# The feed-forward tail: rounding to bf16 on ScalarE, smaller scale steps, alternating down-projection banks

## The edit

In the feed-forward tail ScalarE, not GpSimd, now turns the rounded inputs of all eight tiles into bf16 (`input_to_bf16`, without the minimum with 127), and ScalarE also computes the two weight scales of tiles 0 to 2. The product on VectorE takes the up scale in the same instruction, so that `inner_scale` has two small steps and not three. The down projection alternates between banks 2 and 3 for all tiles and waits for the output before last. VectorE copies the second half of the last tile's turned rows. A one-column `Silu` on ScalarE stands ahead of the waits for the end of the scan. In the lists of ScalarE, VectorE and GpSimd some steps of the last tiles change places. In the diff "..." stands where lines are left out.

```diff
         f_nmean = sb("f_nmean", [P, NT_ACT])
+        f_warm = sb("f_warm", [P, 1])
         C_M2, C_CL2, C_INV2, C_A, C_OUT = range(5)
...
         f_xn, f_max, f_cl = sem("f_xn", POOL), sem("f_max", DVE), sem("f_cl", DVE)
-        f_inv, f_sgs = sem("f_inv", DVE), sem("f_sgs", DVE)
-        f_hi_ready, f_hq = sem("f_hi_ready", POOL), sem("f_hq", POOL)
+        f_inv, f_sgs = sem("f_inv", DVE), sem("f_sgs", ACTE)
+        f_hi_ready, f_hq = sem("f_hi_ready", POOL), sem("f_hq", ACTE)
         f_hqt, f_hqt_sb = sem("f_hqt", PE), sem("f_hqt_sb", ACTE)
...
         f_gu_ready, f_cl2, f_inv2 = sem("f_gu_ready", DVE), sem("f_cl2", DVE), sem("f_inv2", DVE)
-        f_a, f_os, f_gi_ready = sem("f_a", DVE), sem("f_os", POOL), sem("f_gi_ready", ACTE)
+        f_os, f_gi_ready = sem("f_os", POOL), sem("f_gi_ready", ACTE)
         f_gq, f_gqt, f_gqt_sb = sem("f_gq", DVE), sem("f_gqt", PE), sem("f_gqt_sb", ACTE)
+        f_last_half = sem("f_last_half", DVE)
         f_down, f_out = sem("f_down", PE), sem("f_out", DVE)
...
         def f_down_ps(t):
-            return bank(3 if t % 2 and t > 2 else 2)[:, 0:D]
+            return bank(2 + t % 2)[:, 0:D]
...
                     pe.wait_ge(yz_sb, count(NG * GT))
-                if t == 3:
+                if t == 1:
                     pe.wait_ge(x2_ready, count(NT))
-                pe.wait_ge(f_out, count(t if t < 3 else t - 1))
+                if t > 1:
+                    pe.wait_ge(f_out, count(t - 1))
                 for n, cols in enumerate(inner_parts(t)):
-                    pe.wait_ge(f_gqt_sb, count(t + 1 + n))
+                    if n:
+                        pe.wait_ge(f_last_half, count(1))
+                    else:
+                        pe.wait_ge(f_gqt_sb, count(t + 1))
                     for j in range(cols.start // P, cols.stop // P):
...
                 act.wait_ge(f_inv, count(t + 1))
+                act.activation(f_s[t][:, C_SG:C_SG + 2], wmean[:, 0:2], ACT.Copy, scale=f_s[t][:, C_CL:C_CL + 1]
+                               ).then_inc(f_sgs, 1)
                 act.wait_ge(f_hq, count(t - 1))
...
                 act.activation(yz[:, tt % 2], bank(k), ACT.Copy).then_inc(yz_sb, 1)
+
+            def input_to_bf16(t):
+
+                if t < NT_ACT:
+                    act.wait_ge(f_hi_act, count(t + 1))
+                else:
+                    act.wait_ge(f_hi_ready, count(t - NT_ACT + 1))
+                act.wait_ge(f_hqt, count(t - 1))
+                act.activation(f_hqb[t % 2], f_hi[t % 2], ACT.Copy, bias=-MAGIC).then_inc(f_hq, 1)
...
             round_input(0)
-            slot(15)
+            half_slot(15, 0)
+            input_to_bf16(0)
+            half_slot(15, 1)
             round_input(1)
             copy_input(0, SPARE_BANK)
+            input_to_bf16(1)
             copy_input(1, SPARE_BANK)
...
-                act.wait_ge(f_a, count(t + 1))
+                act.wait_ge(f_inv2, count(t + 1))
                 act.wait_ge(f_gq, count(t - 1))
...
                     act.activation(f_gi[t % 2][:, cols], f_gu[t % 2][:, cols], ACT.Copy,
-                                   scale=f_s2[t][:, C_A:C_A + 1], bias=MAGIC).then_inc(f_gi_ready, 1)
+                                   scale=f_s2[t][:, C_INV2:C_INV2 + 1], bias=MAGIC).then_inc(f_gi_ready, 1)
...
                 act.wait_ge(f_down, count(t - 1))
-                for n, cols in enumerate(inner_parts(t)):
+                for n, cols in enumerate(inner_parts(t)[0:1]):
                     act.wait_ge(f_gqt, count(t + 1 + n))
...
+            act.activation(f_warm[:], eps[:], ACT.Silu).then_inc(passed, 1)
             act.wait_ge(y_seed, count(NG * NC))
...
             silu_gate(1)
+            input_to_bf16(2)
             round_inner(0)
...
             copy_yz(1, 1, 2)
+            input_to_bf16(3)
             round_inner(1)
+            copy_input(3, 4)
             round_inner(2)
-            copy_input(3, 4)
             copy_yz(1, 2, 2)
...
             copy_inner(1)
+            input_to_bf16(4)
             round_inner(3)
             copy_input(4, 4)
+            input_to_bf16(5)
             silu_gate(4)
...
             silu_gate(5)
+            input_to_bf16(6)
             round_inner(4)
             copy_input(6, 4)
+            input_to_bf16(7)
             silu_gate(6)
...
             copy_inner(5)
+            round_inner(7)
             copy_inner(6)
-            round_inner(7)
             copy_inner(7)
...
                 dve.reciprocal(col(C_INV), col(C_CL)).then_inc(f_inv, 1)
-                if t < NT_ACT:
-                    dve.tensor_scalar(col(C_SG, 2), wmean[:, 0:2], col(C_CL), None, ALU.mult).then_inc(f_sgs, 1)
...
                 dve.wait_ge(f_gi_ready, count(t - 1))
-                dve.tensor_tensor(f_gu[t % 2], bank(0, 2), f_sg[t % 2], ALU.mult).then_inc(f_gu_ready, 1)
+                dve.wait_ge(*weights_scaled(t))
+                dve.scalar_tensor_tensor(f_gu[t % 2], bank(0, 2), f_s[t][:, C_SU:C_SU + 1], f_sg[t % 2], ALU.mult, ALU.mult
+                                         ).then_inc(f_gu_ready, 1)
...
-                s2, up_scale = f_s2[t], f_s[t][:, C_SU:C_SU + 1]
-
-                def col(c):
-                    return s2[:, c:c + 1]
-
+                s2 = f_s2[t]
                 dve.wait_ge(f_max2, count(t + 1))
-                dve.wait_ge(*weights_scaled(t))
-                dve.tensor_scalar(col(C_CL2), col(C_M2), up_scale, EPS, ALU.mult, ALU.max).then_inc(f_cl2, 1)
+                dve.tensor_scalar(s2[:, C_CL2:C_CL2 + 1], s2[:, C_M2:C_M2 + 1], EPS, 1.0 / 127.0, ALU.max, ALU.mult
+                                  ).then_inc(f_cl2, 1)
                 dve.wait_ge(f_cl2, count(t + 1))
-                dve.reciprocal(col(C_INV2), col(C_CL2)).then_inc(f_inv2, 1)
-                dve.wait_ge(f_inv2, count(t + 1))
-                dve.tensor_scalar(col(C_A), col(C_INV2), up_scale, 127.0, ALU.mult, ALU.mult).then_inc(f_a, 1)
+                dve.reciprocal(s2[:, C_INV2:C_INV2 + 1], s2[:, C_CL2:C_CL2 + 1]).then_inc(f_inv2, 1)
...
                                       ).then_inc(f_gq, 1)
+
+            def copy_last_half():
+
+                t = NT - 1
+                cols = inner_parts(t)[1]
+                dve.wait_ge(f_gqt, count(t + 2))
+                dve.wait_ge(f_down, count(t - 1))
+                dve.tensor_copy(f_gqtb[t % 2].rearrange("p k t -> p (k t)")[:, cols], f_inner(1)[:, cols]
+                                ).then_inc(f_last_half, 1)
...
             ffn_statistics(6)
+            ffn_statistics(7)
             inner_to_bf16(3)
             output(0)
-            ffn_statistics(7)
             input_scale(6)
...
             product(7)
-            inner_to_bf16(6)
             largest(7)
             inner_scale(7)
+            inner_to_bf16(6)
             output(4)
+            inner_to_bf16(7)
             output(5)
-            inner_to_bf16(7)
+            copy_last_half()
             output(6)
...
-            def input_to_bf16(t):
-
-                pool.wait_ge(f_hqt, count(t - 1))
-                pool.tensor_scalar(f_hqb[t % 2], f_hi[t % 2], MAGIC, 127.0, ALU.subtract, ALU.min).then_inc(f_hq, 1)
-
             def scale_weights_of(t):
...
                 pool.wait_ge(f_cl2, count(t + 1))
-                pool.tensor_scalar(s2[:, C_OUT:C_OUT + 1], s2[:, C_CL2:C_CL2 + 1], wmean[:, 2:3], 1.0 / 127.0, ALU.mult,
+                pool.tensor_scalar(s2[:, C_OUT:C_OUT + 1], s2[:, C_CL2:C_CL2 + 1], wmean[:, 2:3], 1.0, ALU.mult,
                                    ALU.mult).then_inc(f_os, 1)
-
-            def rounded_to_bf16(t):
-
-                if t == 0:
-                    pool.wait_ge(delta_ready, count(NG * NC))
-                pool.wait_ge(f_hi_act, count(t + 1))
-                input_to_bf16(t)
...
                                    ).then_inc(f_hi_ready, 1)
-                pool.wait_ge(f_hi_ready, count(t - NT_ACT + 1))
-                input_to_bf16(t)
...
                     offset_input((48, 50, 60).index(hu))
-                if hu in (54, 56):
-                    rounded_to_bf16((54, 56).index(hu))
             weigh(NHU - 1)
-            rounded_to_bf16(2)
             normal_input(3)
...
             scale_weights_of(5)
-            scale_output(3)
             normal_input(6)
             normal_input(7)
+            scale_output(3)
             round_input(6)
```

## The program it belongs to

```python
def _act_quant(x):
    scale = 127.0 / jnp.clip(jnp.max(jnp.abs(x), axis=-1, keepdims=True), 1e-05)
    xq = jnp.clip(jnp.round(x * scale), -128.0, 127.0) / scale
    return x + jax.lax.stop_gradient(xq - x)

def _bitlinear(x, w):
    return jnp.einsum('bsi,oi->bso', _act_quant(x), _weight_quant(w))
...
gate = jax.nn.silu(_bitlinear(x, w_gate))          # 256 -> 1024
up = _bitlinear(x, w_up)                           # 256 -> 1024
return _bitlinear(gate * up, w_down)               # 1024 -> 256
...
x = x + _L0_xattn_ref(_layernorm(x, axis=-1), ctx_1024, mask_BxS2_bk0, ...)
x = x + _L0_attn_ref(_layernorm(x, axis=-1), ...)
x = x + _L0_ffn_ref(_layernorm(x, axis=-1), ...)
```

## Baseline

| what | value |
|---|---|
| median of three runs | 411.49 us |
| the profiled execution | 410.35 us |
| its span | 408.5 us |
| busy share PE, DVE, ACT, POOL | 88%, 85%, 68%, 70% |
| span slices 370 to 380 us: busy PE, DVE, ACT, POOL | 8.38, 7.89, 5.70, 8.10 us |
| 380 to 390 us | 6.80, 7.53, 5.90, 8.36 us, TensorE clock 0.84 |
| 390 to 400 us | 8.11, 8.32, 6.51, 0.65 us, TensorE clock 0.82 |

### Its profile

How to read it: one execution, slowest core, us unless ns; L and a number is a source line. 1 busy time by engine, 2 the same in 40 slices (tenths; PEclk the granted TensorE clock), 3 DMA queues, 4 the chain that set the end, 5 groups by cost and what they waited for, 6 DMA issues and landing times.

```text
span 408.5 us, 8694 instructions
## 1 busy us (share of the span) xinstructions
PE 358.8 (88%) x2882; PEld 244.5 (60%) x2886; DVE 348.8 (85%) x723; ACT 278.8 (68%) x596; POOL 285.9 (70%) x333
## 2 busy tenths in 40 slices
PE   7889999999998999887799899998899788789684
PEld 5566767676675765453455566666676566467353
DVE  1569888797989878958999999989999999897785
ACT  2276599769956993489678979767975552355654
POOL 0065566565657472248999999999999699976820
PEclk9999999999999999999999999999999999999979
DMA  6991011010100000019400000464000000000001
GB/s 204 349 376 56 2 51 36 20 54 1 54 2 0 2 3 0 2 35 263 119 2 0 2 8 22 131 173 110 2 2 0 2 0 2 0 1 2 13 27 65
DMA packets 23040, 22.41 MB, mean 55 GB/s; under 512 B 1075, under 2 KB 20915, under 8 KB 22485
## 3 DMA queue, kind: packets, MB, share of 16 engines
q1 hardware_dynamic: 22436, 21.39, 17.0%
q10 hardware_dynamic: 560, 0.48, 0.4%
HBM read 20.75 MB, written 1.12 MB: 54 GB/s over the span
## 4 chain that ended last, share of the span: by engine, by line
PE 32%; DVE 21%; POOL 19%; issue 14%; ACT 12%; DMA 1%; DVEq 0%; PEld 0%; POOLq 0%; SPq 0%; ACTq 0%; PEldq 0%
POOL both L1897 13%; PE ps L544 7%; DVE both L1601 6%; PE ps L513 4%; ACT both L1181 3%; PE ps L496 3%; PE ps L759 2%; PE ps L531 2%; DVE both L1425 2%; PE ps L749 2%; PE ps L574 2%; ACT both L1016 2%; PE ps L561 2%; PE ps L837 1%; POOL dtb L1938 1%
## 5 line engine op out<-in xcount | busy, mean ns | idle before, releaser
L1897 POOL TENSOR_TENSOR both<-both 128x1024 f32<-128x1024 f32 x64 | 150.4, 2398 | 0.2
L1601 DVE TENSOR_TENSOR_SCAN both<-both,ps 128x1024 f32<-128x1024 f32 x64 | 142.9, 2272 | 3.9 <-PE ps L749 3.7
L1843 POOL TENSOR_SCALAR both<-both,rden 128x256 f32<-128x256 f32 x128 | 62.1, 500 | 61.4 <-DVE rden L1432 61.2
L1181 ACT ACTIVATE both<-delta,a_neg 128x504 f32<-128x504 f32 x120 | 75.0, 706 | 12.2 <-DVE both L1601 12.2
L759 PE MATMUL ps<-con,both 128*128 128x128 f32 x512 | 71.4, 279 | 7.9 <-POOL both L1897 7.8
L1016 ACT ACTIVATE both<-both,negmax 128x256 f32<-128x256 f32 x128 | 63.5, 500 | 15.7 <-DVE negmax L1425 15.7
L759 PEld LDWEIGHTS ps<-con,both 128*128 128x128 f32 x512 | 55.9, 141 | 29.5 <-issue 15.1
L749 PE MATMUL ps<-both 32*128 32x256 f32 x512 | 45.7, 426 | 12.3 <-DVE both L1601 10.2
L1425 DVE CUSTOM_DVE_ANT_0 both<-ps,both 128x256 f32<-128x256 f32 x128 | 47.0, 419 | 6.6 <-PE ps L496 4.4
L513 PE MATMUL ps<-con,both 128*128 128x128 f32 x256 | 38.2, 275 | 0.0
L513 PEld LDWEIGHTS ps<-con,both 128*128 128x128 f32 x256 | 30.6, 141 | 12.7 <-issue 8.0
(11 more groups left out here) (151 smaller groups left out, 618.6 us busy)
## 6 DMA issues: line engine op xcount, KB each, us to landing
both<-bounce SPq DMA_DIRECT2D x16, 512.0 KB, 5.4
both<-in_ctx_t SPq DMA_DIRECT2D x8, 512.0 KB, 3.4
both<-in_wg SPq DMA_DIRECT2D x1, 1024.0 KB, 8.0
both<-in_wu SPq DMA_DIRECT2D x1, 1024.0 KB, 10.0
both<-in_wd SPq DMA_DIRECT2D x1, 1024.0 KB, 12.0
win_sb<-in_win SPq DMA_DIRECT2D x1, 1024.0 KB, 13.5
resid<-in_x SPq DMA_DIRECT2D x1, 896.0 KB, 5.6
both<-in_wkv SPq DMA_DIRECT2D x2, 256.0 KB, 4.1
```

The costliest lines, as they stand in the source:

```text
L1181: act.activation(da[sl % 2].rearrange("p (a s n t) -> p a s n t", a=GT, n=HN, s=2)[:, :, :, n, 1:L], delta[:, idx % RING_D].rearrange("p ( ...
L1601: dve.tensor_tensor_scan(h_sb[:, hu % RING_H], da[e.slot % 2][:, e.tt * HU:(e.tt + 1) * HU], bank(inflow_bank(hu), 2), 0.0, ALU.mult, ALU. ...
L1843: pool.tensor_scalar(s, s, rden[:, u, q:q + 1], 1.0, ALU.mult, ALU.mult).then_inc(normed, 1)
L1897: pool.tensor_tensor(g_sb[:, hu % RING_G].rearrange("p (n s t) -> p s n t", n=HN, s=2), h_sb[:, hu % RING_H].rearrange("p (s n t) -> p s n ...
```

## Measured

Run time went down by 0.94%.

| | before | after |
|---|---|---|
| median | 411.33 us | 406.56 us |
| runs | 13 (409.16 to 692.29) | 13 (405.08 to 409.76) |
| profiled execution | 410.35 us | 405.32 us |
| its span | 408.5 us | 403.5 us |
| busy share PE, DVE, ACT, POOL | 88, 85, 68, 70% | 89, 86, 70, 69% |

The ratio after to before is 0.9906, 95% interval 0.9883 to 0.993: the change saves 0.9%, about 3.9 us (2.9 to 4.8 us). It is taken over the fast executions alone, without the one of 692.29 us; the two medians lie 4.8 us apart.

A forecast was written before the change was run, and what follows sets the result against it. The prediction took GpSimd to bound the kernel up to 361 us. Its terms, 2.3 + 1.8 + 1.6 + 0.2 = 5.9 us, were taken as 5.7 for ScalarE's waits, giving 405.8 us, range 402.8 to 409.0.

The forecast's parts named there:

- term of 2.3 us for the two conversions: End of the scan: without two bf16 conversions between GpSimd's weighings, the last weighing, gate and product of tile 1 come 2.3 us earlier.
- VectorE and TensorE can follow: End of the scan: both engines keep up once GpSimd's two conversions are gone, so the 2.3 us are gained.
- From 362 to 378 us: VectorE, TensorE's output projections, then GpSimd's statistics and normalising take turns on the path; no gain counted.
- term of 1.8 us for tiles 6 and 7: At 378 us: without GpSimd's conversion of tile 5, and with tile 7's statistics first, both tiles come about 1.8 us earlier.
- term of 1.6 us for the own bank of the down projection: Tile 2's down projection no longer waits 1.30 us for tile 1's output; the product of tile 6 starts 1.6 us earlier.
- term of 0.2 us for the new order of the last tiles: Reordered end of tiles 6 and 7: gains about 0.2 us, the path alternating between TensorE and ScalarE as before.
- The strongest way to no gain: ScalarE's eight extra instructions hold up every tile's Silu and rounding, and the product with a scale is slower: 411.5 us.

## Afterwards

### Why the forecast time held and its terms mostly did not

The forecast was 405.8 us (402.8 to 409.0), a gain of 5.7 us; 406.56 us was measured, a gain of 3.9 us by the ratio. That the time held is partly luck. The range was wide (gains of 2.5 to 8.7 us), three of the four terms were too large, by 2.9 us in sum, and the first and largest came true only through a part of the change that the forecast had left out.

**Main cause.** At the end of the scan GpSimd was the bound: it weighed the blocks of scanned states without a gap, 2.33 us each, and two conversions to bf16 of 1.07 us stood between the weighings. Moving them to ScalarE, together with a small VectorE step that would else have got in the way, shortened this stretch by 2.59 us. The move pays only if VectorE can keep up, and with the conversions alone moved it could not: the kernel took 410.11 us (ratio 0.9994), because a VectorE step that computes two weight scales per partition (128x2) waited for the running weighing each time, 1.47, 1.98 and 1.99 us. With that step on ScalarE as well, and nothing else of the change, it took 404.8 us (ratio 0.985, 0.979 to 0.9911; the whole change 0.9906, 0.9883 to 0.993). With the step left on VectorE but split in two of one column each (128x1), it took 404.94 us: each half took 0.19 to 0.20 us and waited for nothing. The stretch runs from the step on GpSimd that makes the offset of tile 1, near 327 us, to the gate product on VectorE that follows the last weighing, near 361 us. It went from 35.28 us to 36.52 us with the first part and to 32.68 us with both (32.69 us with the split step). The reverse agrees: in the changed kernel with two conversions put back on GpSimd the stretch was 35.25 us, although VectorE had no such step.

**The term of 2.3 us for the two conversions** was right in size (2.59 us measured in that stretch), but its step "VectorE and TensorE can follow" was wrong for the conversions by themselves. It held only through the part of the change that I had not counted at all, the weight scales. The rows that show it were in the trace before, and the forecast did not use them: one 128x2 step took 0.21 us beside a conversion, but 1.48 and 0.83 us beside weighings. A duration that varies sevenfold for the same instruction was a wait inside it.

**From 362 to 378 us** the forecast counted nothing, and that was right to 0.2 us: from the gate product to the product of tile 3 (gate times up, one such VectorE instruction for each tile) it took 12.28 us before and 12.50 us after.

**The term of 1.8 us for tiles 6 and 7** said that without GpSimd's conversion of tile 5 (1.53 us), and with the statistics of tile 7 first, their rows come 1.8 us earlier. It came to about 0.9 us. The way from the gate product to the product of tile 4, which stands behind VectorE's wait for the rows of tile 6, took 383.75 - 361.88 = 21.87 us before and 380.50 - 359.56 = 20.94 us after, and the wait itself fell from 1.95 to 1.00 us. With the conversion gone, GpSimd waits 0.60 us for the statistics of tile 6, and the power for their reciprocal root took 0.94 us in place of 0.56 us, beside a bf16 step of VectorE. With the conversions alone moved this part is there too: 385.73 - 364.80 = 20.93 us.

**The term of 1.6 us for the own bank of the down projection** was wrong. It said that the down projection of tile 2, in a PSUM bank of its own, no longer waits 1.30 us for the output of tile 1, and that the product of tile 6 then comes 1.6 us earlier. But with the old banks put back into the changed kernel the product of tile 6 starts 0.02 us later, and the ratio is 0.9911. The down projection waits again (1.03 us), but VectorE, busy with the largest value and the scale of tile 5, is not ready for that product sooner. What I had read as a loss by that wait was the clock of one execution: matmuls took 1.89 us where they take 1.04 us at the full clock, in a stretch with a granted clock of 0.54 to 0.68. With the conversions alone moved and the banks and the wait as before, at a clock of 1.00, the product of tile 6 came 29.11 us after the gate product, against 31.75 us in the profiled execution before. Of these 2.64 us 0.94 us are the term above; the other 1.7 us go with the clock, and so do not belong to the change: from the product of tile 4 to the down projection of tile 2 both kernels took 3.62 us, but from there to the up projection of tile 6 391.63 - 387.37 = 4.26 us at the low clock and 391.86 - 389.35 = 2.51 us at the full one.

**The term of 0.2 us for the new order of the last tiles** has the wrong sign. The shorter inner scale brings the product of tile 7 about 0.6 us nearer to the gate product (32.59 against 33.18 us; with only the scale arithmetic of before put back it is 33.17 us), but from there to the last output the changed kernel takes 400.86 - 392.15 = 8.71 us, and the one with the old order and only conversions and scales moved 400.42 - 392.53 = 7.89 us. In the changed kernel the bf16 of tile 6 comes behind the largest value and the scale of tile 7, and ScalarE rounds tile 7 before it copies the turned rows of tile 6. The turn of tile 6 on TensorE starts 395.82 - 392.15 = 3.67 us after the product of tile 7, against 395.11 - 392.53 = 2.58 us with the old order. The reorder was not run alone, so this reading is argued from the traces. Small steps, banks and order together come to 41.30 against 41.07 us from the gate product to the last output: nothing gained. Whether the smaller change (conversions and scales, 404.8 us) is the faster one is not settled: the intervals overlap, and its runs had the higher clock.

The sum of what the traces show on the path, 2.6 + 0.9 + 0.6 - 0.8 = 3.3 us in place of the forecast's 5.9, fits the 3.9 us of the timed ratio (2.9 to 4.8 us).

**The strongest way to no gain** that the forecast saw had named ScalarE's added instructions and the dearer product. Neither was the danger: the conversions took 0.40 to 0.42 us on ScalarE, and the product with a scale 1.28 us against 1.23 us. The real danger was VectorE's two-column step: with the conversions alone moved the gain was gone (410.11 us).

### What to carry to other kernels

Before taking work off the bounding engine, ask what runs beside the gap that it leaves: here a conversion on GpSimd was the opening in which a VectorE step ran in 0.21 us, and without it the step waited 1.98 us. Look for instructions of one shape whose durations vary, and compare their ends with those of the other engine. A step of 128x2 with all operands in SBUF can be split into two of 128x1, which took 0.19 to 0.20 us each here. Before pricing a wait from one profile, check the granted clock in its window and what the engine behind the wait was doing.

### What the runs showed of the hardware

- A 128x2 f32 tensor_scalar from SBUF to SBUF on VectorE took 0.21 us beside GpSimd's single-input conversion, but 0.83 to 1.99 us beside its two-input tensor_tensor of 128x1024, and it ended with that instruction (340.15 against 340.09 us). Two steps of 128x1 on the same operands took 0.19 to 0.20 us each beside the same work.
- The Trainium skill has a reading for the wait and for its absence. VectorE: DVE Perf Modes, "What auto-detection actually checks", says that the engine by itself takes a mode with both ports when one source and the destination lie in SBUF and the outermost dimension that is not one is even, or equal in both; two columns are even, and a single column has no dimension but one. GPSIMD Engine Reference, "Key points", says that the SBUF interfaces are shared, with contention for VectorE instructions in such a mode. The traces agree for the weighings, with 1.98 us against 0.20 us; no run here read the mode itself. Not every GpSimd instruction made the step wait: beside the conversion it took 0.21 us.
- The reverse shows too: GpSimd's 128x1 power took 0.55 to 0.57 us mostly, and 0.94 us where a bf16 step of VectorE began beside it; the conversion of tile 5 took 1.53 us in place of 1.07 us beside such a step, which itself took its usual 0.69 us.
- The TensorE clock fell to its lower level for some us in some executions and stayed full in others of the same kernel (mean 0.983 to 1.00 over the thirteen runs of the changed kernel). Among the 29 later runs of the kernel before, seven with a mean clock of 0.996 had a median of 409.64 us and nine with one of 0.987 a median of 410.48 us; the changed kernel had 406.25 and 406.97 us at these two, so at equal clock the change saves 3.4 to 3.5 us, an estimate, since the two sets of runs were not taken together.
